# A layernorm's scale moved behind the transposes, and an identity matrix made on the core, in a two-layer graph network

## The diff under test

The head is written anew. h0 is now x with only its mean taken off; since the rectifier lets a positive scale through, the reciprocal root of the variance is applied later, to the scores as they are copied from the banks, to v_col (as v_scale) and to y. The mean comes from one reduction, and the moments for the root follow behind it. GpSimd makes the identity matrix from ones with one select, and it is no longer part of vecs. The loads of fc_t and fp alternate in pieces. TensorE turns h0 in pairs of tiles between the weight products, with a warm-up of 16 and 2 products instead of 18 and 4. k_diag goes: k_max is spread against the identity. r_col is made for head 0 first and for the other seven heads later, and the first tile of attention weights is filled in two pieces of 256 columns.

```diff
-WARM_UP = (18, 4)
+WARM_UP = (16, 2)
...
-for _name, _cols in (("kq_w", 2), ("ident", P), ("fcb", H), ("qk_b", 2), ("bn", 8), ("b_gate", 6), ("b_dist", 2),
-                     ("dist_scale", 2), ("minus_lo", 2), ("fp_b", D), ("b_msg", D)):
+for _name, _cols in (("fcb", H), ("qk_b", 2), ("bn", 8), ("b_gate", 6), ("b_dist", 2), ("kq_w", 2), ("fp_b", D), ("b_msg", D)):
...
-            for i in range(2):
-                sp.dma_start(half(fc_t.rearrange("p h i -> p (h i)"), i), half(fc_t_in, i)).then_inc(fc_loaded[i], 16)
-            sp.dma_start(fp.rearrange("p h d -> p (h d)"), fp_in).then_inc(fp_loaded, 16)
-            sp.dma_start(vecs[:, VEC_FIRST:], vecs_in[:, VEC_FIRST:]).then_inc(vecs_loaded[1], 16)
+            fc_cols, fp_cols = (buf.rearrange("p h d -> p (h d)") for buf in (fc_t, fp))
+            sp.dma_start(half(fc_cols, 0), half(fc_t_in, 0)).then_inc(fc_loaded[0], 16)
+            sp.dma_start(fp_cols[:, 0:2 * D], fp_in[:, 0:2 * D]).then_inc(fp_loaded[0], 16)
+            sp.dma_start(half(fc_cols, 1), half(fc_t_in, 1)).then_inc(fc_loaded[1], 16)
+            sp.dma_start(fp_cols[:, 2 * D:], fp_in[:, 2 * D:]).then_inc(fp_loaded[1], 16)
+            sp.dma_start(vecs[:, VEC_FIRST + P:], vecs_in[:, VEC_FIRST:]).then_inc(vecs_loaded[1], 16)
...
+            pool.wait_ge(consts_ready, 1)
+            pool.affine_select(ident, ones[:, :], [[1, P]], ALU.is_equal, 0.0, base=0, channel_multiplier=-1).then_inc(ident_ready, 1)
...
-                    pe.wait_ge(ln[0]["s_mv"], 1)
+                    pe.wait_ge(ln_shift_ready, 1)
                 pe.matmul(block(slot_b, 0), ones[:, :], ones[:, :], start=True, stop=True)
 
-            def turn_h0(part):
-                pe.wait_ge(ln[0]["s_out"], part + 1)
-                pe.wait_ge(h0_act_ready, part + 1)
-                for t in range(*LN_PARTS[0][part]):
+            def turn_h0(pair):
+                part, by_act = pair // 2, pair % 2
+                pe.wait_ge(h0_act_ready if by_act else ln[0]["s_out"], part + 1)
+                for t in (2 * pair, 2 * pair + 1):
                     last = pe.transpose(block(slot_b, t), h0[:, t, :], ident)
-                last.then_inc(h0_turned, 1)
...
+            def score_weights(part):
+                pe.wait_ge(fc_loaded[part], 16)
+                for h in range(part * H // 2, (part + 1) * H // 2):
+                    last = pe.matmul(w_kq_ps[:, h, :], fc_t[:, h, :], kq_w_wide, start=True, stop=True)
+                last.then_inc(kq_product, 1)
+
+            pe.wait_ge(ident_ready, 1)
+            turn_h0(0)
+            turn_h0(1)
             pe.wait_ge(vecs_loaded[0], 16)
-            for h in range(H):
-                if h % (H // 2) == 0:
-                    pe.wait_ge(fc_loaded[h // (H // 2)], 16)
-                last = pe.matmul(w_kq_ps[:, h, :], fc_t[:, h, :], vecs[:, 0:KQ_WIDE], start=True, stop=True)
-            last.then_inc(kq_product, 1)
-            turn_h0(0)
+            score_weights(0)
+            turn_h0(2)
+            first_value_weights()
+            turn_h0(3)
+            score_weights(1)
             score_bias()
-            first_value_weights()
-            turn_h0(1)
             pe.wait_ge(w_kq_ready, 1)
             pe.wait_ge(w_val_ready, 1)
-            pe.wait_ge(b_sum_ready, 1)
             for t in range(T):
                 if t % (T // 2) == 0:
                     pe.wait_ge(h0_t_ready[t // (T // 2)], 1)
                 scores_and_values(t)
-            other_value_weights(2, 6)
+            other_value_weights(2, 5)
             pe.wait_ge(k_part_ready, 1)
             pe.transpose(kt_ps, k_part[:, :], ident).then_inc(k_part_turned, 1)
-            other_value_weights(6, H)
-            pe.wait_ge(k_diag_ready, 1)
-            pe.matmul(km_ps, ones[0:H, :], k_diag[:, :], start=True, stop=True).then_inc(k_max_spread, 1)
+            other_value_weights(5, H)
+            pe.wait_ge(k_max_ready, 1)
+            pe.matmul(km_ps, k_max[:, :].to_broadcast([H, P]), ident[0:H, 0:H], start=True, stop=True).then_inc(k_max_spread, 1)
             second_values(4, 5, 6, 7)
...
+                    if j + t == 0:
+                        pe.wait_ge(first_cols_filled, 1)
+                    else:
+                        pe.wait_ge(tile_filled, T * j + t + 1)
                     for work in side.get(t, ()):
                         work()
                     scores = ring[:, tile_slot(j, t), :]
                     for i in range(end - first):
+                        if j + t == 0 and i == 2:
+                            pe.wait_ge(tile_filled, 1)
                         last = pe.matmul(o_block(j, i), block(scores, first + i), values[h % 4][:, t, :],
...
-                    last = act.activation(h0[:, t, :], x_in[:, t, :], ACT.Identity, bias=ln_shift[:, t:t + 1],
-                                          scale=ln[0]["rstd"][:, t:t + 1])
+                    last = act.activation(h0[:, t, :], x_in[:, t, :], ACT.Identity, bias=ln_shift[:, t:t + 1])
                 last.then_inc(h0_act_ready, 1)
-            act.wait_ge(kq_product, 1)
-            copy(w_kq.rearrange("p (i h) -> p h i", i=2), w_kq_ps[:, :, 0:2]).then_inc(w_kq_ready, 1)
             act.wait_ge(h0_turned, 1)
             act.activation(half(h0_t, 0), half(slot_b, 0), ACT.Relu).then_inc(h0_t_ready[0], 1)
             act.wait_ge(w_product, 1)
             copy(w_val[:, 0:2, :].rearrange("p h d -> p (h d)"), w_first_ps).then_inc(w_val_ready, 1)
+            act.wait_ge(h0_turned, 2)
+            act.activation(half(h0_t, 1), half(slot_b, 1), ACT.Relu).then_inc(h0_t_ready[1], 1)
+            act.wait_ge(kq_product, 2)
+            copy(w_kq.rearrange("p (i h) -> p h i", i=2), w_kq_ps[:, :, 0:2]).then_inc(w_kq_ready, 1)
 
             act.wait_ge(w_product, 2)
             copy(w_rest[:, 0:4 * D], w_rest_ps[0]).then_inc(w_rest_ready, 1)
             act.wait_ge(w_product, 3)
             copy(w_rest[:, 4 * D:], w_rest_ps[1]).then_inc(w_rest_ready, 1)
 
-            act.wait_ge(q_ready, 1)
-            act.activation(r_col[:, :, :], r_col[:, :, :], ACT.Exp, scale=-HALF_SPAN).then_inc(r_half_ready, 1)
-            act.wait_ge(r_half_ready, 1)
-            act.activation(r_col[:, :, :], r_col[:, :, :], ACT.Square, scale=HALF_C).then_inc(r_col_ready, 1)
+            def query_columns(n, heads):
+                act.wait_ge(q_ready, n)
+                act.activation(r_col[:, heads, :], r_col[:, heads, :], ACT.Exp, scale=-HALF_SPAN).then_inc(r_half_ready, 1)
+                act.wait_ge(r_half_ready, n)
+                act.activation(r_col[:, heads, :], r_col[:, heads, :], ACT.Square, scale=HALF_C).then_inc(r_col_ready, 1)
+
+            query_columns(1, slice(0, 1))
...
+                    if h == 0 and t == 3:
+                        query_columns(2, slice(1, H))
                     if t == 0:
                         copy(values[h][:, :, D:W], v_col[:, :, h:h + 1])
+                        act.wait_ge(v_scale_ready, 1)
                     act.activation(values[h][:, t, 0:D], first_values(t) if h == 0 else block(slot_b, t), ACT.Copy,
-                                   scale=v_col[:, t, h:h + 1]).then_inc(values_ready, 1)
+                                   scale=v_scale[:, t, h:h + 1]).then_inc(values_ready, 1)
...
-                    act.activation(y[:, :, :], h0[:, :, :], ACT.Relu).then_inc(y_ready, 1)
+                    act.wait_ge(ln[0]["s_rstd"], 2)
+                    for t in range(T):
+                        last = act.activation(y[:, t, :], h0[:, t, :], ACT.Relu, scale=ln[0]["rstd"][:, t:t + 1])
+                    last.then_inc(y_ready, 1)
...
-                if layer == 0:
-                    b = (a + b) // 2
-                    dve.scalar_tensor_tensor(out=ln_shift[:, b:b + 2], in0=s["mv"][:, b:b + 2, 0], scalar=-1.0,
-                                             in1=s["rstd"][:, b:b + 2], op0=ALU.mult, op1=ALU.mult)\
-                       .then_inc(ln_shift_ready, 1)
                 for t in range(a, b):
                     last = dve.tensor_scalar(dst[:, t, :], src[:, t, :], s["mv"][:, t, 0:1], s["rstd"][:, t:t + 1],
                                              ALU.subtract, ALU.mult)
                 last.then_inc(s["s_out"], 1)
 
-            dve.wait_ge(x_loaded[0], 16)
-            moments(0, x_in, 0)
-            dve.wait_ge(x_loaded[1], 16)
-            moments(0, x_in, 1)
+            def centre(part):
+                a, b = LN_PARTS[0][part]
+                dve.wait_ge(x_loaded[part], 16)
+                dve.tensor_reduce(x_sum[:, a:b], x_in[:, a:b, :], AX.X, ALU.add).then_inc(x_summed, 1)
+                dve.wait_ge(x_summed, part + 1)
+                dve.tensor_scalar(ln_shift[:, a:b], x_sum[:, a:b], -1.0 / D, None, ALU.mult).then_inc(ln_shift_ready, 1)
+                dve.wait_ge(ln_shift_ready, part + 1)
+                for t in range(a, (a + b) // 2):
+                    last = dve.tensor_scalar(h0[:, t, :], x_in[:, t, :], ln_shift[:, t:t + 1], None, ALU.add)
```

(102 more changed lines are left out.)

## The program it belongs to

```python
h = jnp.maximum(_layernorm(x), 0.0)
# layer 0
feat_proj = (h @ fc_w + fc_b).reshape(bs, n, HEADS, dim).transpose(0, 2, 1, 3)
q = feat_proj @ q_w + q_b
k = feat_proj @ k_w + k_b
logits = q + jnp.swapaxes(k, -1, -2)
masked = leaky_relu(logits + (1.0 - adj[:, None]) * NEG, 0.01)
out = softmax(masked) @ feat_proj
out = sigmoid(out.transpose(0, 2, 1, 3).reshape(bs, n, -1) @ fp_w + fp_b + h)
x = x + out
h = jnp.maximum(_layernorm(x), 0.0)
x = x + gated_unit(h)      # conv1, conv2, kernel of distances, messages, GRU step
```

## Baseline

| | us |
|---|---|
| time, median of 3 | 202.02 (202.02 to 202.05) |
| the profiled execution's own time | 203.01 |
| its span on core 1, the slowest | 201.2 |
| spans of the other cores | 199.3 to 200.2 |
| PE busy in the span of core 1 | 195.2 (97%) |
| DVE busy | 170.7 (85%) |
| ACT busy | 68.9 (34%) |
| granted clock, core 1; core 0 | 0.992; 1.000 |
| PE products of line 544 | 116.0 |

### Profiler output for the unedited kernel

The page is one execution under the profiler, slowest core; times in us unless marked ns, Lnnn a source line. Parts: engine busy times, 40 slices in busy tenths (PEclk is TensorE's granted clock), DMA queues, the critical chain, the costliest instruction groups (busy, mean ns, idle before and its releaser), DMA issues.

```text
span 201.2 us, 3894 instructions; the slowest of 8 cores (199.3 to 201.2 us)
## 1 busy us (share of the span) xinstructions
PE 195.2 (97%) x1567; PEld 188.6 (94%) x1567; DVE 170.7 (85%) x340; ACT 68.9 (34%) x151; POOL 14.8 (7%) x22
## 2 busy tenths in 40 slices
PE   8899999999999999999999999999999999999992
PEld 8898899999999999999999999999989899987892
DVE  1613989999999999999999988768879799999585
ACT  2325381310220032160040040001764895973441
POOL 0600000090000000000000023000202000000000
PEclk9969999999999999999999999999999999999999
DMA  6799419803030300300300000000111011000003
GB/s 166 206 315 334 171 18 237 337 7 104 0 107 0 80 28 0 107 0 10 98 2 0 3 0 0 3 0 0 23 25 20 9 20 18 0 0 0 0 0 104
DMA packets 8160, 12.85 MB, mean 64 GB/s; under 512 B 5008, under 2 KB 5840, under 8 KB 7504
## 3 DMA queue, kind: packets, MB, share of 16 engines
q1 hardware_dynamic: 7920, 12.32, 21.5%
q10 hardware_dynamic: 224, 0.30, 0.4%
HBM read 11.53 MB, written 0.56 MB: 60 GB/s over the span
## 4 chain that ended last, share of the span: by engine, by line
PE 92%; DMA 4%; ACT 2%; DVE 1%; SPq 1%; issue 0%
PE banks L544 57%; PE banks L592 9%; PE banks L644 5%; PE banks L662 4%; DMA fc_t<-in_fc_t 4%; PE banks L706 2%; PE banks L633 2%; PE banks L466 1%; PE banks L465 1%; PE banks L467 1%; PE banks L446 1%; PE banks L569 1%; PE banks L562 1%; PE banks L426 1%; ACT values L751 1%; PE banks L484 1%
## 5 line engine op out<-in xcount | busy, mean ns | idle before, releaser
L544 PE MATMUL banks<-values,ring 128*128 128x129 f32 x1024 | 116.0, 275 | 0.3 <-ACT values L751 0.3
L544 PEld LDWEIGHTS banks<-values,ring 128*128 128x128 f32 x1024 | 115.2, 192 | 0.5 <-issue 0.5
L1004 DVE SCALAR_TENSOR_TENSOR ring<-r_row,p_col,adj_t 128x1024 f32<-128x1024 f32 (+2 forms) x72 | 70.7, 1042 | 4.4 <-PE banks L544 4.3
L763 ACT ACTIVATE values<-banks,v_col 128x128 f32<-128x128 f32 x48 | 13.0, 382 | 31.2 <-PE banks L467 31.2
L1025 DVE SCALAR_TENSOR_TENSOR y<-banks,rden,y 128x128 f32<-128x128 f32 x64 | 17.6, 344 | 0.4
L712 ACT ACTIVATE values<-v_col 128x8 f32<-128x8 f32 x8 | 1.4, 212 | 34.0 <-PE banks L467 33.4
L1004 DVE SCALAR_TENSOR_TENSOR ring<-banks,p_col,adj_t 128x512 f32<-128x512 f32 x16 | 10.8, 744 | 2.5 <-ACT v_col L742 1.8
L1125 DVE TENSOR_TENSOR ring<-ring,adj_t 128x1024 f32<-128x1024 f32 x8 | 9.8, 1221 | 0.5 <-ACT ring L880 0.5
L712 ACT ACTIVATE kern_hi_tiles<-ring 128x1024 fp32r<-128x1024 f32 x8 | 8.5, 1058 | 4.3 <-DVE ring L1125 4.2
L1134 DVE TENSOR_TENSOR kern_lo_tiles<-ring,kern_hi_tiles 128x1024 fp32r<-128x1024 f32 x8 | 9.8, 1221 | 0.0
L592 PE MATMUL banks<-conv_hi 128*128 128x256 f32 (+1 forms) x34 | 8.4, 284 | 0.0
(11 more groups left out here) (215 smaller groups left out, 274.2 us busy)
## 6 DMA issues: line engine op xcount, KB each, us to landing
adj_t<-in_adj_t SPq DMA_DIRECT2D x4, 1024.0 KB, 15.6
r_row<-r_rows SPq DMA_DIRECT2D x7, 512.0 KB, 4.2
layer<-in_raw SPq DMA_DIRECT2D x1, 1472.0 KB, 11.2
fc_t<-in_fc_t SPq DMA_DIRECT2D x2, 256.0 KB, 5.9
fp<-in_fp SPq DMA_DIRECT2D x1, 512.0 KB, 8.2
out_t<-ring SPq DMA_DIRECT2D x4, 128.0 KB, 1.8
late<-in_late SPq DMA_DIRECT2D x1, 368.0 KB, 11.6
ring<-x_blocks SPq DMA_DIRECT2D x16, 20.0 KB, 1.9
```

The costliest lines, as they stand in the source:

```text
L544: last = pe.matmul(o_block(j, i), block(scores, first + i), values[h % 4][:, t, :], start=(t == 0 and i % 3 == 0), stop=(t == T - 1), skip ...
L763: act.activation(values[h % 4][:, t, 0:D], slot_b[:, (2 * i + h % 2) * D:(2 * i + h % 2 + 1) * D], ACT.Copy, scale=v_col[:, t, h:h + 1]).t ...
L1004: dve.scalar_tensor_tensor(out=ring[:, tile_slot(j, t), cols], in0=rows, scalar=p_col[:, t, h:h + 1], in1=adj_t[:, t, cols], op0=ALU.max, ...
```

## A guess before measuring

After the head TensorE sets the pace, so an earlier first product of values and scores should come off the end: 0.8 to 1.1 us ahead of the score products plus savings behind them, about 1.9 us, giving 200.1 us, range 199.2 to 201.2.

## Timing with the edit

About level: a run takes 0.40% less time than it did.

The kernel after takes 201.25 us (median of 5, 201.13 to 201.35), the kernel before 202.05 beside it: the ratio is 0.9960, with a 95% interval of 0.9950 to 0.9971, or 0.80 us less. Forecast were 200.1 us, in a range up to 201.2, and a gain of 1.9. Some executions of every kernel fall into a slower state, in which cores show a lower granted clock: all ratios leave them out, the medians hold all runs unless the text says otherwise. The profiled execution ran in 201.25 us; its slowest core has a span of 199.5, in which PE is busy for 193.5 us (97%), DVE for 171.3 (86%) and ACT for 70.6 (35%).

What follows compares the result with a forecast made beforehand.

Steps and rivals of the forecast that it cites:

- The direction: Whole kernel: the prediction gave faster a chance of 0.91, same 0.04, slower 0.05.
- the head's two sums: Head: gains ahead of the score products (0.8 to 1.1 us) and behind them, together about 1.9 us.
- the first score product: Head: transposes no longer wait for the reciprocal root, so score products start about 10.7 us against 11.52 on core 0.
- the score chain behind it: Behind the score products: k_diag goes, r_col gets shorter, smaller steps are saved, and v_scale takes some back.
- the warm-up of 18 products: Start of the head on TensorE: 18 warm-ups at 0.30 us end near 6.4 us, about 3.9 us of work remaining.
- k_diag with the short r_col: Score chain: k_diag with handover goes (0.27 us); operations on 64 columns become one on 8, about 0.3 us less.
- The other steps: Score chain: smaller ScalarE steps, two-piece first tile, one weight product fewer give 0.3 us; v_scale takes back 0.1 to 0.2.
- the second half of fc_t: Head loads: landing at 9.2 us on some cores, moved about +0.2 us; score products about 10.9 instead of 12.0 us.
- nothing is lost: After the head: with TensorE 1.9 us and VectorE about 0.8 us earlier, VectorE's margin still suffices.
- the fourth addition of VectorE to y: VectorE after the last adj_t: ends at 83.8 us, needed at 85.75; margin of 1.9 us shrinks to 0.8.
- The warning: Head: shorter warm-up and DMA waits idle TensorE, half clock through score products on every core, VectorE binds; about 202.2 us.

## Afterwards

### Why the prediction was wrong in size

**The direction was right, and the head's two sums came out, in part by luck.** The forecast had the first score product 0.8 to 1.1 us earlier, and it came 1.02 us earlier in one pair of profiles (11.96 to 10.94 us, mean of the cores) and at 11.20 us in a second profile. It had about 0.7 us for the score chain behind it, and that went from 7.75 to 7.01 us. Together TensorE began the first head's products at 17.95 us instead of 19.70, 1.75 us earlier where 1.9 was forecast. The terms of both sums were off, and their errors offset each other. The forecast had the warm-up of 18 products end at 6.4 us, at 0.30 us each. It ended at 6.9 to 7.8 us, for a pass (half a product) took 0.21 us at first and 0.11 later; from the first transposes to the score products it then took about 3.5 us where TensorE waited for no load, instead of 4.3. And k_diag with the short r_col was counted at about 0.57 us; put back alone, they cost 0.35. The other steps were counted at 0.1 to 0.2 us net and came to 0.39.

On the core that ended last, core 6, the start fell short as well. TensorE waited there for the second half of fc_t until 10.14 us, which the forecast had at about 9.4, and began the score products at 11.53 us, not at 10.9. Whether the new order of the loads did that was not tried; in the second profile of this kernel no core waited for fc_t.

**The step that failed was "nothing is lost".** The forecast took a gain at the start of a stage that keeps TensorE busy for a gain at the end. It looked for the loss in one place, the fourth addition of VectorE to y, whose margin of 1.9 us it saw shrink to 0.8. That held: on core 6 the addition ended at 83.04 us and TensorE needed it at 83.65, and over the cores the margin was 0.3 to 1.3 us, nowhere gone. The losses were elsewhere, and small (means of the cores): 0.34 us in the two jobs of head 0, 0.13 in the following 108 us, 0.25 ahead of the last feature transposes, 0.04 behind. They sum to 0.76 us and use up the whole 0.74 us that the score chain had gained. Everything behind the first score product takes as long as before, 188.01 us against 187.98.

**The cause of the measured 0.8 us.** TensorE starts its first head 1.75 us earlier and loses 0.76 us of that again, and the measured gain is what is left. About half of it hangs on turning h0 before its root is known. With the moments and the root put back ahead of the transposes, and all else of the new head kept, the first score product came at 11.91 us (11.96 before the change, 11.20 without the root on the same chip), TensorE waiting up to 1.6 us for h0, and the time was 201.67 us against 201.30.

The shorter warm-up, 16 and 2 products instead of 18 and 4, did nothing by itself: put alone into the kernel before it left the first score product at 11.93 us and the ratio at 1.0015 (0.9990 to 1.0040). But the trace shows it to be part of the same step. In the kernel after the change the first half of h0 was finished at 5.64 us on core 0, and TensorE turned it only at 7.02, right behind its warm-up and without idle time:

```profile
4.95 0.69 ACT L738 ACTIVATE h<-x_in,ln_shift 128x128 f32<-128x128 f32 x2 [2.44 <-DVE ln_shift L964]
...
7.02 0.60 PE L432 MATMUL banks<-vecs,h 128*128 128x128 f32 x4
```

It was so on all eight cores, with that half of h0 ready 0.4 to 2.1 us earlier. Eight more passes of 0.11 us would put the transposes an estimated 0.9 us later. The kernel after with the long warm-up was not tried.

With the root put back the kernel was still 0.4 us below the kernel before; what is left there is the shorter score chain (0.74 us, less 0.16 and 0.13 lost behind it). Of the 0.71 us that its start lost against the kernel after, 0.17 came back in head 0's jobs, where TensorE no longer waited for adj_t, and 0.25 in the tail, where a stall of VectorE did not occur. The first is slack of the loads that both parts of the change draw on; the second hangs on the place of an instruction and is luck.

**Where head 0's jobs lose.** Before the change VectorE waited for the last piece of adj_t (0.2 us on core 1, about 1.0 on cores 0 and 5), on cores 2 and 5 also for the third (0.55 and 0.12 us), and TensorE never felt it. The forecast took that to hold. After the change it waited for both pieces on every core. On core 6 it reached the third piece at 20.8 us and waited 1.17 us, and TensorE, which had no filled tile left, stood still for 0.28. On three of eight cores this or the last piece cost 0.3 to 0.8 us. With adj_t loaded in column halves, the half that the first job reads ahead of the other, no core lost anything to adj_t, which is 0.19 of the mean 0.34 us, and the kernel took 200.89 us. The Trainium skill puts the general case in "DMA: Bandwidth & Descriptors", under "Queues, rings and completion order", where each transfer engine takes the descriptors of a ring in order. These traces agree as far as they go: adj_t is issued behind the other loads of the head and lands behind them. VectorE's last wait for it ended at 23.3 to 24.6 us before the change and at 22.8 to 24.4 after, at most half a microsecond earlier on average, while TensorE came 1.75 us earlier.

A fixed 0.16 us remained on every core even then (15.89 against 15.74). The windows of core 5 after the change, for this product's line alone (busy PE, busy PEld, then clock, DMA share, GB/s), place it at the second tile:

```profile
18.40:18.90 0.50, 0.50 (x7) 0.48 (x5) 1.00 0.87 328
18.90:19.40 0.50, 0.50 (x5) 0.43 (x4) 1.00 0.94 344
19.40:19.90 0.50, 0.50 (x7) 0.50 (x6) 1.00 1.10 360
```

Between 18.9 and 19.4 us, where TensorE had just finished the first tile, there are 5 products and 4 weight loads, and in the half microseconds beside it 7, and 5 or 6. VectorE made that second tile from 18.11 to 18.85 us, and TensorE's first product on it began at 19.00. Before the change the first product waited for ScalarE's values while VectorE was already ahead. That VectorE's pace is the whole of the 0.16 us is argued from these times and was not tried.

**The tail.** The changed program has VectorE stand still for 0.30 us, on all eight cores, before one addition at 153 us that the change does not touch, and the feature transposes behind it come 0.25 us later. Moving VectorE's later code by 48 instructions removed it (12.39 us instead of 12.62), and it was absent with the four added waits of the kernel with adj_t by columns (12.37) and with the root put back (12.37); k_diag and the old r_col put back left it (12.62). It hangs on where the instruction stands in the program. The Trainium skill, in "Runtime: NRT & Kernel Launch" under "Instruction fetch mechanics", says that a sequencer fetches its program in blocks of 16 KiB on a queue of its own, and that crossing a block is mostly hidden. The trace has such queues, of kind instruction, with 12 packets and 0.20 MB (about 17 KB each); that this gap is such a crossing fits, and no run shows it directly.

**The warning that did not come true.** As a way to no gain the forecast had TensorE idle and drop to half clock on every core. In both profiles of the kernel after no core did so in the head, although core 6 stood idle for 0.80 us ahead of the second half of fc_t. In the kernel before, core 1 ran at 0.50 from about 11 to 14 us, and its way from the first score product to the first head took 8.55 us instead of 7.75. There is something in the warning all the same: with the shorter warm-up put alone into the kernel before, 6 of 8 runs had a core at a mean clock of 0.992, against 5 of 25 without it. The kernel after had none in nine runs; with its score chain put back, 3 of 10 runs took 204.9 us with one core at a mean of 0.98, and no trace shows why.

**Left open.** The 0.13 us over the 108 us of attention is on all cores of the kernel after and of two of its variants, and absent (108.05 us) where k_diag was put back or, nearly, where the code was moved. No cause was found. Nor was it tried apart what the identity made by GpSimd, the alternating loads of fc_t and fp, and the shorter warm-up within the new head are worth. What makes the warm-up's passes go from 0.21 to 0.11 us, in these traces at anything from 3.9 to 7.4 us, is open too; the granted clock reads 1.00 on both sides.

### What to carry to other kernels

When the stage behind a shortened head has one engine busy all the time, list what that engine will ask for earlier (tiles, transfers, additions) and compare each with its own arrival, the transfers most of all: these do not move with the compute. Where a buffer is first read by halves, load it by halves in that order. Where two things hold the same start back, as the warm-up and the root did here, taking away one of them alone can show nothing. And read a mean over all cores between fixed marks, since which core ends last changes from run to run with the landing of its loads and the pace of its warm-up, and a difference of 0.8 us can hide gains and losses of 1.8 and 0.8.

### What the runs showed of the hardware

- A stall of 0.30 us on VectorE, at one instruction at about 153 us and the same on all eight cores, was there in two programs (the kernel after and that with the old score chain) and gone in the three whose VectorE code was moved or rearranged ahead of it.
- In the head the granted clock of a stretch was 1.00 or 0.50, with values between only in windows that hold a change (0.66 in a window from 10 to 12 us on a core that fell to 0.50 from 12 to 14 us). The Trainium skill, "TensorE: Matmul & The Clock Gate", Part 1, says the same of the gate, that it knows only half and full; the traces agree. Half clock cost a core 0.8 to 0.9 us in the score chain (8.55 us in the kernel before and 8.64 in it with the shorter warm-up, against 7.75). It followed 0.77 us of idle time on core 1 of the kernel before and 1.32 us on core 7 with the shorter warm-up, and did not follow 1.63 us on core 4 with the root put back.
- The warm-up's passes, all of one shape, took 0.21 us each at first and 0.11 later. Core 0 of the kernel after (busy time of PE, passes, then clock, DMA share, GB/s):

```profile
4.50:5.00 0.50, 0.50 (x4) 1.00 0.67 161
5.00:5.50 0.50, 0.50 (x7) 1.00 0.81 188
```

- GpSimd's select made the identity matrix from ones in 0.29 us:

```profile
1.07 0.29 POOL L390 TENSOR_SCALAR_AFFINE_SELECT vecs<-ones 128x128 f32<-128x128 f32 x1
```

- 48 memsets of one column took 1.39 us together on VectorE, 29 ns each.
